# Four-layer graph network: both output or row chunks of an attention slot ahead of its fourth transpose, and the head-output halves later

**Trace summary.** The page is one execution under the profiler, slowest core; times in us unless marked ns, Lnnn a source line. Parts: engine busy times, 40 slices in busy tenths (PEclk is TensorE's granted clock), DMA queues, the critical chain, the costliest instruction groups (busy, mean ns, idle before and its releaser), DMA issues. The chain is left out here.

```text
span 3868.9 us, 62170 instructions
## 1 busy us (share of the span) xinstructions
PE 3657.0 (95%) x21540; PEld 3000.1 (78%) x21540; DVE 2514.9 (65%) x5812; ACT 2562.1 (66%) x5267; POOL 2235.3 (58%) x2321
## 2 busy tenths in 40 slices
PE   7999995999999999997999999999999996999998
PEld 5777773777778787776888888888888885777776
DVE  6888874887887878773444444444444443888886
ACT  6888883888888888882444444444444442888887
POOL 6777765787777867752333333333333333777775
PEclk9999997999999999997999999999999998999999
DMA  2111112000001010002000000000000001111110
GB/s 65 58 58 39 58 34 75 23 26 29 25 25 34 25 34 20 12 17 90 9 20 20 20 20 25 27 26 20 20 20 20 20 12 59 36 45 53 58 50 33
DMA packets 143252, 131.52 MB, mean 34 GB/s; under 512 B 6256, under 2 KB 141552, under 8 KB 142960
## 3 DMA queue, kind: packets, MB, share of 16 engines
q1 hardware_dynamic: 142960, 127.56, 10.2%
HBM read 93.99 MB, written 33.55 MB: 33 GB/s over the span
## 5 line engine op out<-in xcount | busy, mean ns | idle before, releaser
L415 POOL TENSOR_SCALAR L_probs<-L_probs,L_row_recip 128x512 f32<-128x512 f32 x1024 | 696.7, 695 | 341.4 <-DVE L_row_recip L662 337.2
L521 ACT ACTIVATE L_probs<-L_probs,L_row_shift 128x512 f32<-128x512 f32 x1024 | 738.6, 721 | 122.5 <-DVE L_row_shift L653 122.5
L1288 POOL TENSOR_TENSOR L_a<-L_a_full,L_a 128x512 fp32r<-128x512 f32 x256 | 335.3, 1310 | 818.1 <-ACT L_a_full L1337 817.9
L669 DVE TENSOR_TENSOR L_pT<-L_pT_ps,L_pT 128x512 fp32r<-128x512 f32 x1024 | 698.8, 683 | 83.1 <-ACT L_pT L531 72.4
L653 DVE CUSTOM_DVE_ANT_0 L_probs<-L_scores_ps,L_mask 128x512 f32<-128x512 f32 x1024 | 653.8, 686 | 50.2 <-PE L_scores_ps L831 50.2
L868 PE MATMUL L_oT_ps<-L_pT,L_v_sb 128*128 128x512 f32 x2048 | 663.4, 426 | 10.0 <-ACT L_oT_part L506 10.0
L531 ACT ACTIVATE L_pT<-L_pT_ps 128x512 fp32r<-128x512 f32 x1024 | 608.5, 595 | 61.0 <-PE L_pT_ps L851 56.0
L1335 ACT ACTIVATE L_a<-L_a_full 128x512 fp32r<-128x512 f32 x256 | 161.9, 632 | 665.8 <-DVE L_a_full L1451 665.6
L851 PE MATMUL L_pT_ps<-L_ident,L_probs 128*128 128x128 f32 x4096 | 588.8, 276 | 10.5 <-POOL L_probs L415 10.5
L851 PEld LDWEIGHTS L_pT_ps<-L_ident,L_probs 128*128 128x128 f32 x4096 | 468.6, 141 | 145.0 <-issue 68.9
L831 PE MATMUL L_scores_ps<-L_kT,L_qT 64*128 64x512 f32 x3072 | 441.9, 413 | 69.2 <-DVE L_hT L601 35.5
(11 more groups left out here) (148 smaller groups left out, 5943.4 us busy)
## 6 DMA issues: line engine op xcount, KB each, us to landing
L_x_sb<-x SPq DMA_DIRECT2D x64, 512.0 KB, 4.0
L_res<-x SPq DMA_DIRECT2D x64, 512.0 KB, 3.9
x<-L_res SPq DMA_DIRECT2D x48, 512.0 KB, 3.0
L_adj_sb<-adj SPq DMA_DIRECT2D x48, 256.0 KB, 5.0
out<-L_res SPq DMA_DIRECT2D x16, 512.0 KB, 3.0
L_adj_sb<-adj_t SPq DMA_DIRECT2D x16, 256.0 KB, 4.2
L_probs<-L_qkv SPq DMA_DIRECT2D x2, 768.0 KB, 7.3
L_probs<-L_qkv SPq DMA_DIRECT2D x1, 1536.0 KB, 8.6
```

What stands on the lines that cost most here:

```text
L415: nc.gpsimd.tensor_scalar(part, part, row_recip[:, h % 4, q:q + 1], 1.0, ALU.mult, ALU.mult,).then_inc(probs_ready, 1)
L521: nc.scalar.activation(part, part, ACT.Exp, bias=row_shift[:, h % 4, q:q + 1], scale=-1.0, accum_out=row_sum[:, h % 4, q:q + 1],).then_inc ...
L669: nc.vector.tensor_tensor(pT[LO][:, i % RING], pT_ps[:, i % BANKS], exact(pT[HI][:, i % RING]), ALU.subtract).then_inc(pT_lo, 1)
L1288: nc.gpsimd.tensor_tensor(a_sb[LO][:, t], a_full[:, t], exact(a_sb[HI][:, t]), ALU.subtract).then_inc(tanh_lo, 1)
```

**Starting point.**

| what | value |
|---|---|
| time, median of 3 runs | 3872.01 us (3869.09 to 3872.37) |
| the profiled execution's own time | 3870.57 us |
| its span | 3868.9 us |
| TensorE busy | 3657.0 us (95%) |
| TensorE weight loads busy (beside the matmuls) | 3000.1 us (78%) |
| ScalarE busy | 2562.1 us (66%) |
| VectorE busy | 2514.9 us (65%) |
| GpSimd busy | 2235.3 us (58%) |

**Reference program.**

```python
def _L0_gnn_ref(x, adjacency_mask, Wq, Wk, Wv, Wo, bo):        # L3 is the same; L1 has 8 heads and a layer norm of its own
    q = split_heads(x @ Wq); k = split_heads(x @ Wk); v = split_heads(x @ Wv)
    sim = jnp.einsum('bhid,bhjd->bhij', q, k) * scale
    sim = jnp.where(adjacency_mask[:, None, :, :], sim, neg)
    attn = jax.nn.softmax(sim, axis=-1)
    out = jnp.einsum('bhij,bhjd->bhid', attn, v)
    out = out.transpose(0, 2, 1, 3).reshape(x.shape[0], x.shape[1], INNER)
    return out @ Wo + bo
...
h = jnp.maximum(_layernorm(x, axis=-1), 0.0)
x = x + _L0_gnn_ref(h, adj, ...)
h = jnp.maximum(_layernorm(x, axis=-1), 0.0)
x = x + _L1_gnn_ref(h, adj, ...)
h = jnp.maximum(_layernorm(x, axis=-1), 0.0)
x = x + _L2_gnn_ref(h, adj, ...)
h = jnp.maximum(_layernorm(x, axis=-1), 0.0)
x = x + _L3_gnn_ref(h, adj, ...)
```

**Patch.** In slots with a = 1 the second chunk x1 now follows x0 directly on TensorE, ScalarE and VectorE, ahead of the fourth transpose, its high half and its low half. On ScalarE `output_hi` moves from ahead of x0 to the end of the slot. On GpSimd `output_lo` moves behind the slot's second pair of normalisations. No instruction is added or removed, and no buffer changes.

```diff
@@ gpsimd, slot @@
                         residual(j // PAIRS)
+                    if exists(j + 1):
+                        normalise(j + 1, a, 1)
                     if a == 1 and exists(j - 1):
                         output_lo(j - 1)
-                    if exists(j + 1):
-                        normalise(j + 1, a, 1)
@@ scalar, slot @@
                     next_exps(3)
+                    chunk("v", 0)
+                    chunk("x0", 1)
+                    chunk("x1", 1)
+                    pT_first(h, 3)
                     if a == 1 and exists(j - 1):
                         output_hi(j - 1)
-                    chunk("v", 0)
-                    chunk("x0", 1)
-                    pT_first(h, 3)
-                    chunk("x1", 1)
```

**Estimate beforehand.** The prediction took TensorE to set the time, with its idle time in the attention layers recoverable: 29 us in layers 0 and 3 plus 18 us in layer 1, 47 us together, giving 3825 us, range 3808 to 3850.

**Effect.** Faster: a run takes 1.2% less time than it did.

| | before | after |
|---|---|---|
| time, median of 4 runs | 3872.19 us (3869.09 to 3873.64) | 3823.28 us (3822.10 to 3824.38) |
| span of the profiled execution | 3868.9 us | 3822.7 us |
| TensorE busy | 3657.0 us (95%) | 3656.3 us (96%) |
| ScalarE busy | 2562.1 us (66%) | 2551.3 us (67%) |
| VectorE busy | 2514.9 us (65%) | 2513.4 us (66%) |

The ratio is 0.9878, with a 95% interval of 0.9864 to 0.9893: the change saves 48.9 us. The profiled executions themselves took 3870.57 and 3824.38 us (the slowest of the four after), 46.2 us apart. TensorE does the same work in the same busy time; what went is idle time. The question is whether it is the idle time that the change was meant for.

What follows compares the result with a forecast made beforehand.

Steps and rivals of the forecast that it cites:

- TensorE bounds the time, and its idle time is the prize: TensorE, busy 95% of the span, sets the time; its largest touched wait, at the scores' second half, is 61.1 us.
- The chain of a row-chunk slot loses 1.04 us in layers 0 and 3: Second-half scores matmul starts 1.04 us earlier in 28 slots of layers 0 and 3, 29 us together; 0.28 us wait left.
- 1.2 us a slot in layer 1: In layer 1, where the wait is longer, 15 waits ahead of the scores' second half each shrink 1.2 us: 18 us.
- Nothing counted in the output-chunk slots: Later fourth transpose and head-output split ahead of the next output copy cost nothing, since ScalarE idled 1.34 us there.
- The forecast's way to a slower time: Split delays output copy; TensorE waits 0.6 us in 48 output-chunk slots (29 us), row-chunk gain halves: about 3878 us; slower, 0.05.

**Why the prediction was right.**

The kernel became 48.9 us faster (3872.19 to 3823.28 us), and the forecast was 47 us (3825 us). Below, a row-chunk slot is one whose two side chunks x0 and x1 are rows of a later batch, an output-chunk slot one in which they are halves of an output projection, and the head-output split is ScalarE's `output_hi`. The main cause of the outcome: in 43 row-chunk slots TensorE stood still ahead of the second half of the scores until VectorE had read those chunks out of the PSUM banks that the scores need. These waits fell from 61.1 to 14.7 us, by 46.4 us, and the profiled span fell by 46.2 us (3868.9 to 3822.7 us), at unchanged TensorE busy time (3657.0 and 3656.3 us).

- **TensorE bounds the time, and its idle time is the prize.** Right. Its waits at this one place fell, its busy time hardly moved, and the profiled span followed: 46.4 us of waits, 46.2 us of span. With the chunk order alone the waits fell by 25.4 us and the profiled span by 25.4 us. The medians lie 48.9 us apart, 2.7 us more than the profiled executions; the waits don't explain that remainder.
- **The chain of a row-chunk slot loses 1.04 us in layers 0 and 3.** Right: the mean wait there went from 35.5/28 = 1.27 to 5.3/28 = 0.19 us, by 1.08 us. The forecast read the chain from start times on ScalarE and VectorE: the head-output split starts 0.52 us ahead of the first chunk on ScalarE, VectorE follows 0.62 us behind ScalarE, and its two low halves would stand back to back. In the kernel after they do: 0.63 us behind ScalarE, both in 1.29 us, 0.14 us to the matmul. The forecast added full durations (0.69 + 0.68 us), but consecutive VectorE instructions start about 0.60 us apart, so 0.28 us of wait was forecast and 0.19 us came.
- **1.2 us a slot in layer 1.** A little too much, and the one term of the sum that the forecast did not work out from a timeline. Measured is 25.6/15 = 1.71 down to 9.4/15 = 0.63 us, so 1.08 us, as in the other layers. The longer wait of layer 1 suggested a larger gain; but what the change takes out of the chain are the same two instructions, 0.52 us on ScalarE and 0.60 us on VectorE, and the longer part (ScalarE's and VectorE's own instructions on the chunks, 0.78 and 0.80 us against 0.59 and 0.68 us) stays. The sum was hardly hurt: 30.2 us measured against 29 in layers 0 and 3, 16.2 against 18 in layer 1. The two errors partly cancel, which is luck.
- **Which move gives what.** The prediction gave only their sum; the runs split it. The chunk order alone gave a kernel of 3846.45 us and 25.4 us less waiting; the later head-output halves alone 3844.19 us and 20.5 us less waiting (that run's time also has 8.3 us less TensorE busy time in it). The waits add up to 45.9 us; over 43 slots that is 0.59 and 0.48 us each, close to the 0.60 and 0.52 us that the two instructions held their engines. Within the second move, the GpSimd half was not tried by itself; TensorE's waits for GpSimd's normalised probabilities are 10.5 us before and 10.8 us after, which gives no sign that it counts.
- **TensorE's own order.** With only TensorE's order put back (fourth transpose between the two chunks again) the kernel took 3819.56 us, ratio 0.987 (0.9853 to 0.9886) to the kernel before, against 0.9878 (0.9864 to 0.9893) for the whole change, with the same 14.7 us of waits. Even in the old order TensorE has the second chunk done by about the time that ScalarE comes to it: in one slot of layer 0 at 322.91 us, and ScalarE's pair of high halves runs from 322.41 to 323.55 us, its second one from about 322.96.
- **Nothing counted in the output-chunk slots.** Right as far as the trace shows. The forecast's way to a slower time was that the later split delays the output copy and TensorE waits some 0.6 us for it in each of 48 slots. TensorE's waits for that copy rose from 10.0 to 11.3 us in all, and all nine lie at the ends of the layers, none inside them, where most of these slots are. But the reason given (ScalarE had 1.34 us to spare) covers ScalarE alone, and the result rests on VectorE's order as well: with VectorE's order alone put back, the output chunks made a new wait of 31.8 us in 43 slots, the row chunks' waits came back to 57.5 us, and the kernel took 3915.78 us, slower than before the change. VectorE then stood behind a transpose that TensorE does only after both chunks, with the chunk whose bank TensorE needs right behind it.
- **The idle time of other engines is not a cost.** ScalarE's wait for the transposes rose from 56.0 to 153.9 us, and VectorE's waits for the scores, 50.2 us before, are no longer in the trace. No time was seen to hang on either: with TensorE's order alone put back, ScalarE's wait is 71.2 us, and the kernel's time is the same within the noise.

The Trainium skill, Perfetto Trace Analysis, section Identifying Performance Opportunities, says that the same gap repeating on the engine that should be saturated can mean that there isn't enough SBUF or PSUM for the next tile. The trace agrees on where to look: the 43 gaps lie at two PSUM banks that the scores and the chunks share. Here no bank was added, and 46.4 of 61.1 us went by releasing the banks sooner.

**What to carry to other kernels.**

When the bounding engine waits for a buffer, follow the release back through the queues of the engines that empty it, and ask of each instruction in that chain whether it belongs to the release; what doesn't can go behind it, and in this kernel each such instruction was worth about its start-to-start time (0.52 us on ScalarE and 0.60 us on VectorE), not more, however long the wait was. Check every in-order queue that takes part: with VectorE's order alone left behind, the gain of 48.9 us became a loss, while TensorE's, the producer's, made no difference that could be told; ScalarE's chunk order was not put back alone.

**What the runs showed of the hardware that was not expected.**

The same 21540 matmuls were busy for 3648.7 to 3672.8 us in the six kernels told of here, which differ only in order, with mean granted clocks of 0.982 to 0.978. Such a difference moves a time by several microseconds beside any wait: the kernel with the later halves alone came out some 6 us better than its waits explain. Most of the lower clock sits between the layers, as in the kernel before (the stretches' columns: from and to, us; busy time and count of TensorE's matmuls, its weight loads, VectorE, ScalarE, GpSimd; granted clock as a share of full speed; DMA share; GB/s):

```profile
600.00:620.00 20.00, 0.00 (x0) 0.00 (x0) 8.08 (x18) 3.71 (x2) 9.74 (x10) 0.50 0.78 256
620.00:640.00 20.00, 8.03 (x26) 5.98 (x28) 3.65 (x7) 2.75 (x4) 12.01 (x11) 0.56 0.13 41
640.00:660.00 20.00, 13.98 (x81) 10.61 (x78) 13.84 (x49) 11.37 (x29) 12.81 (x17) 0.83 0.00 0
660.00:680.00 20.00, 18.60 (x125) 14.66 (x126) 15.94 (x38) 16.64 (x37) 16.06 (x19) 1.00 0.09 27
```

Between layers 0 and 1 TensorE does nothing for a stretch of 20 us and the granted clock is 0.50 (1.2 of 2.4 GHz). In the next stretch TensorE is busy for 8.03 us at a mean clock of 0.56, then for 13.98 us at 0.83, and then for 18.60 us at 1.00. A few dips lie inside a layer: in the kernel with VectorE's order alone put back, seven stretches of 10 us in layer 1, in five places, have a mean clock of 0.83 to 0.94, each place right behind a TensorE wait of 1.7 us for a row chunk (0.6 us at most in the changed kernel, which has no such stretch). A wait of that length didn't always bring a dip: the kernel before has 15 waits of 1.71 us on average in that layer and three such stretches.
